# Sandwich layer on eight cores: weight casts spread evenly, and ten pairs of the shared first layer moved among the routed loads

### Which function is being tuned?

```python
# x: (2, 8192, 1024); H = 16 heads of 64
x = x + layernorm(attn(layernorm(x)))      # attn: (q k^T / 8 * decay * causal) v * silu(x wg^T), then wo; rope on q, k
x = x + layernorm(ffn(layernorm(x)))
# ffn, for each token: 2 of 16 experts (INTER = 512), chosen by a grouped softmax gate, and one shared MLP of width 1024
h  = silu(xf @ We1[e] + be1[e]) * (xf @ We3[e] + be3[e])
y  = sum over the token's experts of weight * (h @ We2[e] + be2[e])
z  = (silu(xf @ ws1 + bs1) * (xf @ ws3 + bs3)) @ ws2 + bs2
ffn = y + z
```

### What was edited?

The casts of wg, wq and wo, until now issued together at the second tile, and those of the shared and experts' weights go out one by one, in two of every three steps of the first stage (30), one in each step of the second and one more in every fourth (20), and ten behind it. The table of the query rotation has two buffers. ScalarE does the next tile's norm, the state's and the transposes' evictions before the second norm; one product with the gate stands ahead of a mask. Of the 32 shared pairs 22 stay; one runs behind the first product of each of the first ten routed loads, which use places 0 and 1 only; places 2 and 3 join from load 11. The transposes of the combine weights move behind the last routed product, and the first loads of the residual wait for that product. Some small tiles get other addresses (not shown).

```diff
-NS1 = 32
+NS1, NI = 32, 10
+NSA = NS1 - NI
...
+def place_of(k):
+
+    if k <= NI:
+        return k % 2
+    return (2, 3, (NI - 1) % 2, NI % 2)[(k - NI - 1) % 4]
+
+def uses(k):
+
+    same = [j for j in range(k + 1) if place_of(j) == place_of(k)]
+    return len(same), same[-2] if len(same) > 1 else None
+
+def expert_unit(k, ic):
+
+    return 4 * k + 2 * min(k, NI) + ic
...
-    qcs = A.alloc("qcs_sb", [128, 2 * D], F32)
+    qcs = A.alloc("qcs_sb", [128, 2, 2 * D], F32)
...
-                if t + 1 < NO:
-                    sp.wait_ge(s["rope_rdy"], q_half(t, 1) + 1)
-                    sp.dma_start(out=qcs[:, :], in_=qcs_in[t + 1, :, :]).then_inc(s["ld_qc"], 16)
+                if 1 <= t < NO - 1:
+                    sp.wait_ge(s["rope_rdy"], q_half(t - 1, 1) + 1)
+                    sp.dma_start(out=qcs[:, (t + 1) % 2, :], in_=qcs_in[t + 1, :, :]).then_inc(ld_qc[(t + 1) % 2], 16)
...
-            sp.wait_ge(s["y_mm"], 2 * (tile_of(28) + 1))
+            sp.wait_ge(s["y_mm"], 2 * NTILE)
...
+            def cast_next(n):
+
+                if n < 6:
+                    cast_half(("wg", "wq", "wo")[n // 2], n % 2, s[("ld_wg", "ld_wq", "ld_wo")[n // 2]])
+                elif n < 12:
+                    cast_shared(n - 6)
+                else:
+                    cast_expert(n - 12)
...
-                if g == 1:
-                    cast_weight("wg", s["ld_wg"])
-                    cast_weight("wq", s["ld_wq"])
-                    cast_weight("wo", s["ld_wo"])
-                if g >= 4 and g % 2 == 0:
-                    if g < 16:
-                        cast_shared(g // 2 - 2)
-                    else:
-                        cast_expert(g // 2 - 8)
+                if g >= 3 and g % 3:
+
+                    cast_next(g // 3 * 2 + g % 3 - 3)
...
                 if t < NO:
-                    cast_expert(16 + 2 * t)
                     q_sum(t, 0)
                     q_sum(t, 1)
-                    cast_expert(17 + 2 * t)
+                    cast_next(30 + t)
+                    if t % 4 == 3:
+                        cast_next(46 + t // 4)
...
-                if k >= 4:
-                    pool.wait_ge(s["y_mm"], 2 * (tile_of(k - 4) + 1))
+                last = uses(k)[1]
+                if last is not None:
+                    pool.wait_ge(s["y_mm"], 2 * (tile_of(last) + 1))
                 elif k >= 2:
                     pool.wait_ge(s["s3_mm"], NS1)
...
+            for n in range(50, 60):
+                cast_next(n)
             bound = pool.alloc_register("last_row")
             pool.reg_mov(bound, E * 128 - 1)
             pool.wait_ge(s["cast_e"], 48 * E)
...
-            for n in range(NS1):
+            for n in range(NSA):
                 shared_first(n)
...
+            def shared_between(j):
+
+                n = NSA + j
+                tb, ic = n // 8, n % 8
+                for i, (w, done) in enumerate(((ws1_sb, "s1_mm"), (ws3_sb, "s3_mm"))):
+                    bank = unit_bank(expert_unit(j, 4 + i))
+                    for c in range(8):
+                        last = pe.matmul(bank[:, :], w[:, c, ic * 128:(ic + 1) * 128],
+                                         Xln2_fm[:, c, tb * 512:(tb + 1) * 512], start=(c == 0), stop=(c == 7))
+                    last.then_inc(s[done], 1)
...
             for k in range(NLOAD):
...
+                if k < NI:
+                    shared_between(k)
                 expert_second(k)
+            pe.wait_ge(s["y_ev"], 2 * NTILE)
+            combine_transposes(0)
+            combine_transposes(1)
+            pe.wait_ge(s["cb_ev"], 2)
...
+                if g + 3 < GT:
+                    norm1(g + 3)
                 if t >= 2:
                     act.wait_ge(s["nm2"], t - 1)
                     act.activation(a_sb[:, :], a_sb[:, :], AF.Identity, bias=rn2[:, 1:2],
                                    scale=rn2[:, 0:1]).then_inc(s["an_rdy"], 1)
-                    act.wait_ge(s["nm3"], t - 1)
-                    if t >= 3:
-                        act.wait_ge(s["tx2_mm"], t - 2)
-                        act.wait_ge(s["st_x"], 16 * (t - 2))
-                    act.activation(xln2[:, :], xres[:, t % 2, :], AF.Identity, bias=rn3[:, 1:2],
-                                   scale=rn3[:, 0:1]).then_inc(s["xln2_rdy"], 1)
-                if g + 3 < GT:
-                    norm1(g + 3)
...
                 if t < NO:
                     act.wait_ge(s["tq_mm"], t + 1)
                     act.activation(q_fm[:, :, :], PT[:, :, :], AF.Identity).then_inc(s["tq_ev"], 1)
+                if t >= 2:
+                    act.wait_ge(s["nm3"], t - 1)
+                    if t >= 3:
+                        act.wait_ge(s["tx2_mm"], t - 2)
+                        act.wait_ge(s["st_x"], 16 * (t - 2))
+                    act.activation(xln2[:, :], xres[:, t % 2, :], AF.Identity, bias=rn3[:, 1:2],
+                                   scale=rn3[:, 0:1]).then_inc(s["xln2_rdy"], 1)
...
                 if attend:
+                    gated(t - 1, 0)
                     mask(t - 1, 2)
-                    gated(t - 1, 0)
```

More of the change, by code:

```diff
@@ L140, in build_nc @@
     rcf = A.alloc("rcf_sb", [128, 384], F32)
-    rcb = A.alloc("rcb_sb", [128, 416], BF16)
-    comb_fm = A.alloc("comb_fm", [E + 1, TCORE], BF16)
-    w17 = A.alloc("w17", [128, NO, 32], BF16)
     wts = A.alloc("wts", [128, NO, 2], F32)
@@ L147, in build_nc @@
     tix = A.alloc("tix", [128, NTILE], I32)
-    bn4 = A.alloc("bn4", [128, 2, 6], F32)
-    mv4 = A.alloc("mv4", [128, 3, 2], F32)
-    rn4 = A.alloc("rn4", [128, 3, 3], F32)
     rc_gb, rc_iota = rcf[:, 0:16], rcf[:, 16:32]
@@ L154, in build_nc @@
     rc_thr, bsh, rc_p, rc_ld = rcf[:, 304:320], rcf[:, 320:336], rcf[:, 336:337], rcf[:, 337:337 + NLOAD]
-    rc_i128, rc_tv = rcb[:, 0:128], rcb[:, 128:160]
-    ones_sq, upper = rcb[:, 160:288], rcb[:, 288:416]
     Xln2_fm = A.alloc("Xln2_fm", [128, 8, TCORE], BF16)
@@ L206, in build_nc @@
     be2s = over("be2s", [E + 1, D], BF16, 32 * KB + SLOT)
+    comb_fm = over("comb_fm", [E + 1, TCORE], BF16, 34 * KB + SLOT)
     acc = over("acc", [128, 3, D], F32, 96 * KB)
@@ L213, in build_nc @@
     sil = A.alloc("sil", [128, 2, 512], BF16)
+    bn4 = A.alloc("bn4", [128, 2, 6], F32)
+    mv4 = A.alloc("mv4", [128, 3, 2], F32)
+    rn4 = A.alloc("rn4", [128, 3, 3], F32)
+    w17 = A.alloc("w17", [128, NO, 18], BF16)
     A.off = attn_base + 96 * KB + SLOT
@@ L234, in build_nc @@
     tilehot = A.alloc("tilehot", [128, 2 * NO, 2 * NTILE], BF16)
+    rcb = A.alloc("rcb_sb", [128, 416], BF16)
+    rc_i128, rc_tv = rcb[:, 0:128], rcb[:, 128:160]
+    ones_sq, upper = rcb[:, 160:288], rcb[:, 288:416]
     assert A.off <= nc.lookup_mloc(he).addr
@@ L278, in build_nc @@
         ld_kc = [s["ld_kc0"], s["ld_kc1"], s["ld_kc2"], s["ld_kc3"]]
+        ld_qc = [s["ld_qc0"], s["ld_qc1"]]
         ld_xr = [s["ld_xr0"], s["ld_xr1"]]
@@ L308, in _ @@
             sp.dma_start(out=rcf[:, :], in_=rcf_in[:, :]).then_inc(s["ld_rc"], 16)
-            sp.dma_start(out=rcb[:, :], in_=rcb_in[:, :]).then_inc(s["ld_rc"], 16)
             sp.dma_start(out=st[:, 8 * D:W13].bitcast(F32), in_=eb_in[:, :]).then_inc(s["ld_eb"], 16)
@@ L315, in _ @@
                 load_tab(g + 2)
-            sp.dma_start(out=qcs[:, :], in_=qcs_in[0, :, :]).then_inc(s["ld_qc"], 16)
+            for t in range(2):
+                sp.dma_start(out=qcs[:, t, :], in_=qcs_in[t, :, :]).then_inc(ld_qc[t], 16)
             for t in range(NO + 2):
@@ L344, in _ @@
                     sp.dma_start(out=ws2_sb[:, :, :], in_=sst[2, :, :].rearrange("(c p) i -> p c i", p=128)).then_inc(s["ld_s2"], 16)
+            sp.wait_ge(s["w_ev"], 2 * NO)
+            sp.dma_start(out=rcb[:, :], in_=rcb_in[:, :]).then_inc(s["ld_rc"], 16)
             for i in range(NTILE):
@@ L363, in _, with cast_half @@
         def _(pool):
+            def cast_half(n, hf, done):
+                src = w_in[n].rearrange("(c p) o -> p c o", p=128)
+                pool.dma_start(out=wsb[n][:, :, hf * 512:(hf + 1) * 512],
+                               in_=src[:, :, hf * 512:(hf + 1) * 512]).then_inc(done, 16)
             def cast_weight(n, done):
[L365 to L368, removed]
+                cast_half(n, 0, done)
+                cast_half(n, 1, done)
+            def cast_next(n):
[5 more added lines that the diff above has]
+                    cast_expert(n - 12)
             def cast_shared(n):
@@ L470, in gather_weights @@
             def gather_weights(k):
-                if k >= 4:
-                    pool.wait_ge(s["y_mm"], 2 * (tile_of(k - 4) + 1))
+                last = uses(k)[1]
+                if last is not None:
+                    pool.wait_ge(s["y_mm"], 2 * (tile_of(last) + 1))
                 elif k >= 2:
                     pool.wait_ge(s["s3_mm"], NS1)
-                pool.indirect_dma_start(out=wslot[k % 4][:, :], out_offset=None, in_=st[:, :],
```

(67 more changed lines are left out.)

### Where does the old version spend its time?

One profiled execution on the slowest core, in us unless ns is written; L12 is line 12 of the kernel. 1 busy time (PEld: TensorE's weight loads), 2 busy tenths in 40 slices (PEclk: granted clock), 3 DMA queues, 4 the chain that ended last, 5 costly groups with the idle time before them and its releaser, 6 DMA issues.

```text
span 1609.3 us, 26049 instructions; the slowest of 8 cores (1584.4 to 1609.4 us)
## 1 busy us (share of the span) xinstructions
PE 1288.4 (80%) x8841; PEld 732.6 (46%) x8841; DVE 749.9 (47%) x1294; ACT 427.7 (27%) x561; POOL 531.6 (33%) x694
## 2 busy tenths in 40 slices
PE   1794999999986788788788839999888775488871
PEld 0352555555543454454454414446666554365320
DVE  1563666666634445445434515723233321133866
ACT  1121222222221432433332312123222221122111
POOL 2542455455524334334424420013212111021742
PEclk9897999999997999899889959999999997799985
DMA  9699788888897988888887960049999999973886
GB/s 174 114 198 141 130 140 153 134 152 146 155 180 103 190 164 151 178 177 143 161 161 129 159 217 1 1 183 307 322 330 322 319 286 282 280 259 122 308 274 210
DMA packets 111263, 304.01 MB, mean 189 GB/s; under 512 B 11280, under 2 KB 62736, under 8 KB 105568
## 3 DMA queue, kind: packets, MB, share of 16 engines
q0 software_dynamic: 66352, 178.18, 57.4%
q1 hardware_dynamic: 44784, 124.18, 23.6%
HBM read 339.65 MB, written 102.30 MB: 275 GB/s over the span
## 4 chain that ended last, share of the span: by engine, by line
PE 46%; DMA 28%; issue 9%; DVE 7%; POOL 4%; ACT 3%; SPq 2%; DVEq 0%; ACTq 0%; POOLq 0%
PE PU L546 22%; DMA xg<-xrow,tix 17%; DMA out<-xo 5%; PE PU L612 4%; PE PU L557 3%; PE PT L536 3%; DMA wv_sb<-wv 3%; PE PU L779 3%; PE PU L716 3%; POOL xres L450 2%; DMA xt<-x_all 2%; PE PS L716 2%; PE PS L793 1%; DVE ropeB L980 1%; PE PS L567 1%
## 5 line engine op out<-in xcount | busy, mean ns | idle before, releaser
L546 PE MATMUL PU<-wv_sb,xfm 128*128 128x512 bf16 x1024 | 237.7, 384 | 31.7 <-DVE ropeB L980 18.2
L546 PE MATMUL PU<-wk_sb,xfm 128*128 128x512 bf16 x1024 | 237.1, 383 | 31.8 <-DVE ropeB L980 20.5
L406 POOL TENSOR_TENSOR k_tm<-ropeA,ropeB 128x512 bf16<-128x512 f32 x128 | 162.0, 1265 | 158.5 <-DVE ropeB L980 158.2
L779 PE MATMUL PU<-xT,wslot 128*128 128x256 bf16 (+1 forms) x1984 | 173.3, 249 | 3.4 <-ACT xT L925 1.7
L779 PEld LDWEIGHTS PU<-xT,wslot 128*128 128x128 bf16 x1984 | 157.6, 99 | 23.8 <-issue 6.6
L546 PEld LDWEIGHTS PU<-wk_sb,xfm 128*128 128x128 bf16 x1024 | 98.2, 98 | 151.0 <-issue 36.5
L546 PEld LDWEIGHTS PU<-wv_sb,xfm 128*128 128x128 bf16 x1024 | 97.7, 99 | 137.0 <-issue 36.6
L839 ACT ACTIVATE xfm<-PT 128x1024 bf16<-128x1024 bf16 x64 | 65.5, 1023 | 313.9 <-PE PT L536 313.6
L978 DVE TENSOR_TENSOR ropeA<-PU,kcs_sb 128x512 f32<-128x512 f32 x128 | 88.5, 691 | 94.4 <-PE PU L546 70.1
L1013 DVE TENSOR_TENSOR masked<-PC,causal_sb 128x512 bf16<-128x512 f32 x64 | 44.1, 689 | 184.8 <-PE PC L581 184.8
L476 POOL DMA_INDIRECT wslot<-st,lix x31 | 31.3, 1010 | 297.2 <-PE PS L793 116.8
(11 more groups left out here) (216 smaller groups left out, 1824.7 us busy)
## 6 DMA issues: line engine op xcount, KB each, us to landing
st<-We POOLq DMA_DIRECT2D x48, 1024.0 KB, 21.4
xt<-x_all SPq DMA_DIRECT2D x64, 512.0 KB, 9.2
ydr<-y_sb SPq DMA_DIRECT2D x47, 512.0 KB
qcs_sb<-qcs SPq DMA_DIRECT2D x16, 1024.0 KB, 15.5
xres<-x_all SPq DMA_DIRECT2D x16, 512.0 KB, 7.1
xscr<-xres SPq DMA_DIRECT2D x16, 512.0 KB, 13.0
xo<-xscr SPq DMA_DIRECT2D x16, 512.0 KB
out<-xo SPq DMA_DIRECT2D x16, 512.0 KB
```

The source lines that it names most:

```text
L406: pool.tensor_tensor(k_tm[:, g % 2, hf * 512:(hf + 1) * 512], ropeA[:, n % 2, :], ropeB[:, n % 2, :], ALU.add).then_inc(s["rope_add"], 1)
L546: last = pe.matmul(bank[:, :], xfm[:, g // 2 % 2, c, g % 2 * 128:(g % 2 + 1) * 128], wsb[w][:, c, hf * 512:(hf + 1) * 512], start=(c == 0) ...
L779: last = pe.matmul(PU[n % 3][:, l * 256:l * 256 + nt], w[:, l, c, ic * 128:(ic + 1) * 128], xT[:, k % 2, c, 0:nt], start=(c == 0), stop=(c ...
```

### How fast was the old version?

| what | value |
|---|---|
| median of 3 runs | 1605.2 us (1601.43 to 1607.45) |
| profiled execution | 1611.42 us |
| span of its slowest core | 1609.4 us (others from 1584.4) |
| TensorE / VectorE / ScalarE / GpSimd busy | 80% / 47% / 27% / 33% |
| step of the first stage, undisturbed | 7.8 us |
| gate logits begin (the attention is over) | 957.41 us |
| lists of tokens written | 1039.2 us |
| 16 matmuls of a shared pair | 3.45 us |
| 64 matmuls of a two-tile load's first product | 7.0 us |
| two routed loads, from the chain of waits | about 30 us |
| first and last start of the routed first product | 1084.2 and 1477.8 us |

### What did the forecast say?

Attention was taken to set the pace up to about 957 us, and DMA to bound the routed stage. Attention -100 and losses of +31 (13, 15, 3) gave -69, so 1536 us, range 1485 to 1580.

### What happened to the run time?

Change in run time: +1.4%.

The changed kernel takes 1629.05 us (median) beside 1606.33 us for the kernel before in the same comparison: a ratio of 1.0138 with a 95% interval of 1.0087 to 1.0189. It is slower by 1.4%; 1536 us were forecast. Each median takes in one slow execution, 5 to 6% longer than the others; the ratio leaves these out. The profiled execution took 1630.3 us, the span of its slowest core (core 2) is 1628.8 us.

What follows compares the result with a forecast made beforehand.

Steps and rivals of the forecast that it cites:

- The step that failed: Routed stage, first ten loads on two places: a load waits for the product before last, period about 16.3 us, +13 us.
- The strongest way to a slower end: First stage: 30 casts saturate DMA, loads of x stall again, and the routed stage loses 30 us: 1620 us.
- the other half: Second part of the strongest way to a slower end: the routed stage loses 30 us.
- The attention, -100 us forecast: Attention, up to about 957 us: first stall -25, second stall -20, 16 shorter steps -55.
- 16 x 3.4 = 55 us: Attention's last 16 steps: ScalarE freed and fewer casts bring a step from 29.9 to some 26.5 us, -55 us.
- The stalls, -45 forecast: Attention's two single stalls, 35.5 us on a load of x and 30.3 us at GpSimd's casts: -25 and -20.
- The -25: Attention: spreading out the casts removes most of the 35.5 us stall on a load of x, -25 us.
- The -20: Attention: spread casts remove, less surely, most of the 30.3 us in which GpSimd can't issue a cast, -20 us.
- The held gather, +15 us forecast: Shared stage: the last ten casts, 10 us each, end later than the token lists and hold the first gather, +15 us.
- ten pairs leaving the shared stage would buy little: Shared stage: the 35 us that leave it buy little, because the token lists and not TensorE release the gathers.
- The late transposes of the combine weights: Transposes moved behind the last routed product: +3 us.

### Why was the prediction wrong?

**The main cause.** In the changed kernel the first ten routed loads come some 23 us apart instead of 14, which costs 92.2 us (233.3 us in place of 141.1 from load 0 to load 10) and outweighs the 70 us that the attention gained. The loads are paced by a closed circle: with two places the weights of load k+1 wait for the second product of load k-1; the tokens of load k+1 are gathered behind those weights on the same queue and land some 11 to 12 us after their own issue; TensorE, which works in order, transposes them before it comes to the second product of load k; and that product frees the place for the next weights. When only the tokens of these loads were gathered ahead of their weights, the kernel took 1547.87 us, ratio to the kernel before 0.9644, with a load every 15.4 us.

**The step that failed.** The prediction took the routed stage as bound by DMA and its own matmuls and summed a period of 16.3 us from first product, pair, second product and transposes, +13 us for ten loads over the 15 us that it took for a load before (14.1 by the starts of the products). It asked when a place comes free, and not what must land before TensorE reaches the product that frees it. With the landing counted, 1 us to the issue, 12 us of landing, 2 us of transposes, 5 us of pair and 3.5 us of second product make the 23 to 24 us. DMA at a share of 0.50 and TensorE busy for 25.5 of 40 us were the sign of it here: nothing is full, and yet each waits for the other.

**The strongest way to a slower end** was named as a first stage that saturates DMA, with 30 us lost in the routed stage. DMA was indeed full there (share 1.02 from 240 to 440 us, 0.79 before), and four loads of x took 14 to 19 us to land; but TensorE stood still on x for 12.7 us in all, where one late load had cost it 21.5 before, and the first stage ended 4.5 us earlier. The slower end came by the other half, at three times its size.

**The attention, -100 us forecast, -70 measured.** The step was sized too small: 16 x 3.4 = 55 us were forecast; 29.9 us went to 23.8, and 13 steps alone gave 83 us. That ScalarE's wait for the roots of the second norm, 11.5 us in a step, lay in the way fits: it is gone, and TensorE is busy for 311 of 320 us. But the second buffer of the rotation table and the earlier product with the gate changed along with it and weren't tried apart, and fewer casts weren't the reason: with the old casts and the new order an undisturbed step also took 23.8 us. The stalls, -45 forecast, gave nothing in all. The -25 were taken off a load of x of 35.5 us, which is its time to landing; TensorE stood still at it for only 21.5 us, and the first stage gained 4.5. The -20 were taken off the blocked issue, which still stops GpSimd for 23.3 us (30.3 before) and now holds TensorE for 22.8 us of it instead of 13.5, as it waits for sums of GpSimd that come behind the cast; from the first gate product to that of the third step the time grew by 8 us. The end of the attention came 9.8 us later after its last gate product: SyncE took 22.8 us (14.1 before) to issue the three loads of the shared weights that stand ahead of the last load of x for the residual. So the sum came within 30 us partly by luck. What the sparser casts did save wasn't forecast: with the old casts at the new, shorter steps (1577.69 us in one execution, beside 1544.11 with the sparser ones, both with four places and all pairs ahead), GpSimd is stopped a second time, for 43.9 us, and the attention ends near 931 us instead of 886 (middle of the cores). On x, the Trainium skill's page "DMA: Bandwidth & Descriptors", section "Issuing engines are not separate DMA queues", says that DMAs from different engines run on the same 16 engines and interleave; the trace agrees, as loads of x that SyncE issues take 14 to 19 us to land while GpSimd's casts are under way and DMA stands at up to 1.02.

**The held gather, +15 us forecast:** about 11 us, from lists at 972.6 us to the first gather at 984.2 us. The gather began 101 us after the issue of the first of the ten casts, so 10 us each was right.

**The pairs.** That ten pairs leaving the shared stage would buy little was right: the stretch from the gate logits to the first routed product is 11.5 us shorter, not 35, because the first gather waits for the last casts and the lists. With four places and all pairs ahead the kernel took 1544.11 us, ratio 0.9598 (0.955 to 0.9645), beside 0.9644 (0.9613 to 0.9675) with the pairs among the loads and the tokens first: no gain is shown. With the pairs ahead and the circle kept it took 1606.13 us at 20.5 us a load: the pairs lengthen the circle but don't make it. The late transposes of the combine weights lie in a tail that grew by 7.3 us (3 forecast); which part of it is theirs wasn't tried.

### What carries over to other kernels?

Before taking buffers away, follow the circle: from the instruction that frees a buffer, through the load that it releases, to everything that the engine does in program order before it frees the next one; if the landing of that load lies in it, the period is the sum and not the larger of load and work. On a queue in order, put a small transfer that is needed early, and has a free buffer, ahead of a large one that waits for a place; what it gains is an earlier issue, not a faster landing. And do not put work "into idle time" of a stage without asking what releases the next stage: here it was the gathers, behind casts and lists, and not TensorE.

### What did the runs show of the hardware?

A small gather (tokens, 256 KB) issued 1.3 us behind a 3 MB one, on GpSimd's queue, landed 10.7 to 12.6 us after its issue in the circle. With the tokens issued ahead of their own weights it still stood behind the weights of the load before and landed some 15 us after its issue (1039.2 to 1054.6 us); only because it went out a load earlier did TensorE wait for none in the ten loads. The Trainium skill's page "DMA: Bandwidth & Descriptors", section "Two DMAs through the same engine are not ordered", says that within one queue of one DMA engine descriptors start in order; these two orders of issue agree with it.

GpSimd can be stopped at the issue of a casting DMA: for 18.8 to 35.2 us at the start of the second stage, on every core of all six kernels, and, with the old denser casts at the new shorter steps, a second time for 39 to 46 us. TensorE, which waits for GpSimd's sums, stood still for 6.7 to 18.2 us of the first stop in the kernel before and for 20.4 to 26.6 us in the changed one, over the cores. One or two casts had gone out in the 20 us ahead of the one that was stopped; what it waits for stays open. SyncE can be held too: the issue of one of its 2 MB loads took 21.3 us on the slowest core of the changed kernel (9.0 us before).

In the circle the granted clock was 0.83 over a stretch in which TensorE was busy for 25.5 of 40 us, with up to 7.9 us of waiting for tokens in each load; that is a mix of the 1.2 and 2.4 GHz levels; it was 1.00 with the tokens first, at 38.0 of 40 us. So the waits seem to cost twice: about 2 us of a load's 24 went with the clock (a pair of 4.6 to 5.3 us instead of 3.6, two transposed tiles of 1.9 instead of 1.1).
